# Tokens of the first feed-forward made during the last values of attention, its up-projections run five tiles ahead, GpSimd sharing the rounding, a layer norm per batch, and a second attention fused with the last feed-forward

## The chip, the cores and the metric

The program runs on one core of one Trainium2 chip. The metric is the time of one execution on the device, in microseconds (us). TensorE (PE) multiplies matrices, VectorE (DVE), ScalarE (ACT) and GpSimd (POOL) work elementwise, and SyncE (SP) issues most of the DMAs. Each engine runs its own instructions in order, and semaphores order the engines among each other.

## The reference, cut to what matters

Four batches of 256 tokens (eight tiles of 128 tokens, 512 wide) go through two layers. The context has 1601 rows for each batch.

```python
x = x + L0_xattn(layernorm(x), ctx)     # one head, 512 wide
x = x + L0_ffn(layernorm(x))            # below
x = x + L1_xattn(layernorm(x), ctx)     # 4 key/value heads x 8 query heads of 128
x = x + L1_ffn(layernorm(x))            # base + top-2 of 28 LoRA experts of rank 8
# L0_ffn
act_quant(x):  s = 127 / max|x| over the token;  round(x * s) clipped to int8, / s
weight_quant(w): ternary {-1, 0, 1} * mean|w|
h = act_quant(x) @ weight_quant(w_up).T          # 512 -> 2048
y = act_quant(relu(h)**2) @ weight_quant(w_down).T   # 2048 -> 512
```

The second attention takes as keys and values the context and the normalised tokens of the batch, 1857 in all ("latent" keys and values are those of the tokens). Nearly all products are made of three fp16 products (`mm3`: high by high, high by low, low by high), so that a tile that leaves PSUM is written twice: ACT writes the high half, DVE the rest.

## The kernel before, in words

The program is a row of blocks. At the end of a block all engines wait for each other.

`prepare` makes the weights of the first attention. `attention0` runs over the four batches, the last of them written out by itself. At the end of a batch come 13 value tiles (`("v", kt)`, kt = 0 to 12): PE multiplies, ACT writes the high half and DVE the low half into `vst` (`lo`, L735), SP stores them in four portions (`value_stores`, the last one in four DMAs by `last_values`). PE has two banks for this. In the last batch DVE also makes the first two tokens of the feed-forward between the value tiles (`quantised_token`, L128 to L135). The block ends when all stores have landed.

`ffn0` takes the eight token tiles one after the other. `up(n)` is 16 matmuls into banks 0 to 3, from which ACT writes `hr` (`relu`, four instructions; a bank is free for the next tile after it). DVE squares them and takes the maximum (`squares`, L1168), ACT scales and adds a large constant (`scale`, L1150), DVE takes it off again, which rounds (`integers`, L1185), SP issues two transposing DMAs (L1105) of 1024 columns, `down(n)` is 16 matmuls, and `result(n)` with the row moments closes the tile. `up` runs two tiles ahead of `down`, and `hr` has three buffers (R = 3). Token n + 2 is made between `squares(n)` and `integers(n)`.

`layer_norm_turned` is a block by itself, used twice: statistics of all eight tiles, one POOL power for all, then for each tile a normalisation on DVE, a turn on PE, and the two halves on ACT and DVE. SP issues the first loads of the next stage there.

`attention1` runs over 16 units (4 key/value heads by 4 batches) of 8 heads each, 128 steps. A step has two halves (q = 0, 1): scores on PE, row maximum on DVE, exponentials and high half of the weights on ACT, low half on DVE, transposes of both by SP; the weights of step G - 2 are multiplied with the values (`attend`), and the output of step G - 3 is projected (`project`). Four steps stand in front of a hardware loop, and the last 12 steps behind it.

`ffn1` loads its weights in the layer norm's block, turns them (`prep`, ten tiles), and then goes over the eight token tiles: `gates`, `base`, the choice of experts on DVE (`gated`), the turn of the gated values, the LoRA product, and the result.

Of the kernel before, what the change touches and what calls it, by code (L numbers as in the profile page):

```python
# [8 lines left out]
u32 = mybir.dt.uint32  # L9
# [73 lines left out]
def layer_norm_var(nc, chain, K, stats, s_var, moments):  # L83

    mv, ve, yh = stats
    for n in moments:
        last = row_moments(nc, K, n)
    if moments:
        chain(last)
    for n in range(NT):  # L90
        last = nc.vector.bn_aggr(mv[:, n, :], K["st"][:, n, :])
    chain(last)
    nc.vector.tensor_scalar(ve[:, :], mv[:, :, 1], EPS, None, ALU.add).then_inc(s_var, 1)


def layer_norm_inverse(nc, dve, chain, stats, s_var, s_pow):

    mv, ve, yh = stats
    dve.wait_ge(s_var, 1)
    dve.wait_ge(s_pow, 1)  # L100
    chain(nc.vector.tensor_tensor(yh[:, 1, :], yh[:, 0, :], yh[:, 0, :], ALU.mult))
    chain(nc.vector.tensor_tensor(yh[:, 1, :], yh[:, 1, :], ve[:, :], ALU.mult))
    chain(nc.vector.tensor_scalar(yh[:, 1, :], yh[:, 1, :], -0.5, 1.5, ALU.mult, ALU.add))
    nc.vector.tensor_tensor(yh[:, 2, :], yh[:, 0, :], yh[:, 1, :], ALU.mult).then_inc(s_var, 1)
    dve.wait_ge(s_var, 2)
# [8 lines left out]
def x_rows(K, n):  # L114
    return K["x"][:, n, :] if isinstance(n, int) else K["x"][:, bass.ds(n, 1), :].rearrange("p a d -> p (a d)")


def unit_of(nc, M, q):

    nc.vector.tensor_scalar(M["unit"][:, q:q + 1], M["sx"][:, q, 0:1], M["tot"][:, 0, 1:2], 1.0 / 127.0, ALU.mult,  # L120
                            ALU.mult).then_inc(M["unit_ready"], 1)


def quantised_token(nc, K, M, n, q, chain):

    mv, _, yh = M["f_stats"]
    xln, xq, sx = M["xln"], M["xq"], M["sx"]
    chain(nc.vector.tensor_scalar(xln[:, q, :], x_rows(K, n), mv[:, bass.ds(n, 1), 0:1].rearrange("p a c -> p (a c)"),  # L128
                                  yh[:, 2, bass.ds(n, 1)], ALU.subtract, ALU.mult))
    chain(nc.vector.tensor_reduce(sx[:, q, 0:1], xln[:, q, :], AX.X, ALU.max, apply_absolute_value=True))  # L130
    chain(nc.vector.tensor_scalar(sx[:, q, 0:1], sx[:, q, 0:1], EPS, None, ALU.max))
    chain(nc.vector.reciprocal(sx[:, q, 1:2], sx[:, q, 0:1]))
    chain(nc.vector.tensor_scalar(sx[:, q, 1:2], sx[:, q, 1:2], 127.0, None, ALU.mult))
    chain(nc.vector.tensor_scalar(xln[:, q, :], xln[:, q, :], sx[:, q, 1:2], MAGIC, ALU.mult, ALU.add))
    nc.vector.tensor_scalar(xq[:, q, :], xln[:, q, :], MAGIC, 127.0, ALU.subtract, ALU.min).then_inc(M["xq_ready"], 1)  # L135


TOKEN_CHAIN = 6
# [6 lines left out]
def build(nc, x, ctx4, Wq0, bq0, Wk0, bk0, Wup, Wdn, Wq1, Wk1, Wv1, Wo1, baseW, gateW, loraA, loraB, out):  # L145
# [5 lines left out]
    with ExitStack() as keep:  # L151
        def sbk(name, shape, dt):
# [11 lines left out]
            "part": sbk("ffn_part", [128, 2, NFP], fp32),  # L164
        }
        with ExitStack() as a:
# [10 lines left out]
                "nat": a.enter_context(nc.sbuf_tensor("ctx_nat", [128, 2, KT0, D], fp16)),  # L177
                "ctT": a.enter_context(nc.sbuf_tensor("ctx_T", [128, 2, KT0, DC, 128], fp16)),
                "loaded": [a.enter_context(nc.semaphore(f"ctx_loaded{j}")) for j in range(len(CUT0))],
                "turned": [a.enter_context(nc.semaphore(f"ctx_turned{j}")) for j in range(len(CUT0))],  # L180
                "vst": a.enter_context(nc.sbuf_tensor("v_stage", [128, 2, KVH, 4, 2, HD], fp16)),
                "xq": a.enter_context(nc.sbuf_tensor("xq", [128, QT, D], bf16)),
                "xqT": a.enter_context(nc.sbuf_tensor("xqT", [128, QT, DC, 128], bf16)),
                "x_turned": [a.enter_context(nc.semaphore(f"token_turned{i}")) for i in range(2)],
                "sx": a.enter_context(nc.sbuf_tensor("sxf", [128, QT, 3], fp32)),
                "unit": a.enter_context(nc.sbuf_tensor("unit", [128, QT], fp32)),
# [1746 lines left out]
```

## Time and profile before

| | us |
|---|---|
| median of 3 runs | 2375.52 (2362.98 to 2379.11) |
| the profiled execution, its own time | 2377.33 |
| its span, first to last instruction | 2375.5 |
| PE busy | 2214.9 (93%) |
| DVE busy | 1738.9 (73%) |
| ACT busy | 1308.1 (55%) |
| POOL busy | 475.4 (20%) |

Times in the rows are counted from the start of the span. The profiled execution took 1.8 us more than the median; its own time is 1.8 us more than its span. A share of busy time is a mean over stages that have different limits, so the stages are looked at one by one.

### The profile page before, as it was taken

How to read it: one execution, taken by the hardware profiler on the slowest of the kernel's cores; microseconds unless marked ns; L12 is line 12 of the kernel's file. 1: busy time of each engine (PE TensorE's matmuls, PEld its weight loads, DVE VectorE, ACT ScalarE, POOL GpSimd, SP SyncE). 2: the span in 40 equal slices, each digit the busy share in tenths (PEclk: the TensorE clock that was granted, in tenths of full speed). 3: DMA queues.
4: the chain of work that ended last, by engine and by line, in shares of the span. 5: the costliest groups of instructions: out<-in, count | busy, mean ns of one | idle time of the engine just before them, and what ended most of it. 6: DMA issues, size and time to landing. Idle time of an engine off the chain costs nothing. (4 is left out here: it accounts for less than half of the span.)

```text
span 2375.5 us, 40650 instructions
## 1 busy us (share of the span) xinstructions
PE 2214.9 (93%) x14826; PEld 1426.3 (60%) x14830; DVE 1738.9 (73%) x2663; ACT 1308.1 (55%) x1963; POOL 475.4 (20%) x851
## 2 busy tenths in 40 slices
PE   6998989797689999999999999899999999999978
PEld 3544444343357666666776666667666667667655
DVE  5554545356678887877888788788878878888866
ACT  3232323124366676766666666566766656666741
POOL 2888887500010000000000000000000100000000
PEclk8999999898899999999999999999999999999999
DMA  8787788743489999999999999999999999999971
GB/s 257 239 204 255 200 265 186 182 117 75 139 160 153 195 167 163 181 196 200 165 188 167 165 190 184 211 166 178 180 150 194 189 210 169 172 186 162 162 138 38
DMA packets 1164037, 421.62 MB, mean 177 GB/s; under 512 B 1115714, under 2 KB 1115714, under 8 KB 1163842
## 3 DMA queue, kind: packets, MB, share of 16 engines
q1 hardware_dynamic: 1150450, 381.21, 82.9%
q0 software_dynamic: 10240, 33.56, 4.5%
q10 hardware_dynamic: 3152, 4.20, 0.5%
q8 instruction: 129, 2.11, 0.4%
q14 instruction: 66, 0.54, 0.1%
HBM read 98.52 MB, written 45.63 MB: 61 GB/s over the span
## 5 line engine op out<-in xcount | busy, mean ns | idle before, releaser
L1367 ACT ACTIVATE weights<-ps,row_max 128x1024 f32<-128x1024 f32 (+1 forms) x512 | 525.3, 1031 | 397.3 <-DVE row_max L1438 397.3
L1436 DVE TENSOR_REDUCE row_max<-ps 128x1 f32<-128x1024 f32 (+1 forms) x512 | 552.0, 1120 | 205.4 <-PE ps L62 197.2
L1417 DVE SCALAR_TENSOR_TENSOR weights<-weights,row_sum 128x1857 f16<-128x1857 f32 x256 | 550.7, 2151 | 27.8 <-ACT weights L1373 27.5
L1373 ACT ACTIVATE weights<-weights,row_sum 128x1857 f16<-128x1857 f32 x256 | 473.1, 1848 | 138.2 <-DMA weightsT<-weights 97.3
L60 PE MATMUL ps<-weightsT,values 128*128 128x256 f16 x1792 | 488.4, 273 | 1.7 <-issue 1.7
L62 PE MATMUL ps<-weightsT,values 128*128 128x256 f16 x1792 | 488.4, 273 | 0.0
L61 PE MATMUL ps<-weightsT,values 128*128 128x256 f16 x1792 | 488.4, 273 | 0.0
L60 PE MATMUL ps<-keys,qT 128*128 128x512 f16 (+1 forms) x1024 | 372.8, 364 | 34.5 <-ACT weights L1367 25.7
L61 PE MATMUL ps<-keys,qT 128*128 128x512 f16 (+1 forms) x1024 | 372.1, 363 | 0.0
L62 PE MATMUL ps<-keys,qT 128*128 128x512 f16 (+1 forms) x1024 | 371.4, 363 | 0.0
L1342 POOL COPY weights<-weights 128x63 f16<-128x63 f16 x256 | 60.8, 237 | 1528.2 <-ACT weights L1373 1528.2
L60 PEld LDWEIGHTS ps<-weightsT,values 128*128 128x128 f16 x1792 | 175.1, 98 | 27.0 <-issue 2.8
L60 PEld LDWEIGHTS ps<-keys,qT 128*128 128x128 f16 x1024 | 100.3, 98 | 150.5 <-ACT weights L1367 23.4
L61 PEld LDWEIGHTS ps<-weightsT,values 128*128 128x128 f16 x1792 | 175.3, 98 | 23.9
L62 PEld LDWEIGHTS ps<-weightsT,values 128*128 128x128 f16 x1792 | 175.3, 98 | 20.3
L61 PEld LDWEIGHTS ps<-keys,qT 128*128 128x128 f16 x1024 | 101.2, 99 | 108.8 <-issue 4.4
L62 PEld LDWEIGHTS ps<-keys,qT 128*128 128x128 f16 x1024 | 100.4, 98 | 104.4 <-issue 4.1
L60 PE MATMUL ps<-xT,wq_s 128*128 (+1 forms) x512 | 140.4, 274 | 2.5 <-issue 1.6
L61 PE MATMUL ps<-xT,wq_s 128*128 (+1 forms) x512 | 140.4, 274 | 0.0
L62 PE MATMUL ps<-xT,wq_s 128*128 (+1 forms) x512 | 140.3, 274 | 0.0
L735 DVE SCALAR_TENSOR_TENSOR k_stage<-ps,k_stage 128x512 f16<-128x512 f32 (+1 forms) x64 | 35.9, 574 | 103.8 <-ACT k_stage L657 103.8
L60 PE MATMUL ps<-ctx_T,wk_split 128*128 128x512 f16 (+1 forms) x256 | 83.5, 345 | 29.0 <-DVE k_stage L735 10.7
(269 smaller groups left out, 3584.2 us busy)
## 6 DMA issues: line engine op xcount, KB each, us to landing
values<-v_scr SPq DMA_DIRECT2D x16, 832.0 KB, 5.8
k_scr<-k_stage SPq DMA_DIRECT2D x16, 801.0 KB, 7.4
keys<-k_scr SPq DMA_DIRECT2D x16, 801.0 KB, 5.9
ctx_raw<-in_ctx_dram SPq DMA_DIRECT2D x12, 1024.0 KB, 13.6
v_scr<-v_stage SPq DMA_DIRECT2D x12, 1024.0 KB, 5.2
wp_raw<-in_L_xattn_Wq_dram POOLq DMA_DIRECT2D x32, 256.0 KB, 4.6
fp_raw<-in_L_ffn_w_up_dram SPq DMA_DIRECT2D x16, 512.0 KB, 5.5
wq_scr<-wp_spl POOLq DMA_DIRECT2D x32, 256.0 KB, 4.9
```

The lines of the kernel that those rows point to most:

```text
L60: nc.tensor.matmul(out, a[0], b[0], start=start, stop=False)
L61: nc.tensor.matmul(out, a[0], b[1], start=False, stop=False)
L62: return nc.tensor.matmul(out, a[1], b[0], start=False, stop=stop)
L735: nc.vector.scalar_tensor_tensor(dst, src, scale, hi, ALU.mult, ALU.subtract).then_inc(done, 1)
L1342: nc.gpsimd.tensor_copy(hl[:, q, 0, NK:NKA], hl[:, q, 0, NK - LAST:NK - LAST + DUP]).then_inc(hi_packed, 1)
L1367: nc.scalar.activation(sc[:, q, o:o + w], scores_half(f), ACT.Exp, bias=mx[:, q, 2:3], scale=1.0 / (SQ * SX), accum_out=rs[:, q, f:f + 1]) ...
L1373: nc.scalar.activation(hl[:, q, 0, 0:NK], sc[:, q, :], ACT.Copy, scale=rs[:, q, 3:4]).then_inc(h_done, 1)
L1417: nc.vector.scalar_tensor_tensor(dst, src, scale, hi, ALU.mult, ALU.subtract).then_inc(done, 1)
L1436: last = nc.vector.reduce_max(mx[:, q, f:f + 1], scores_half(f), AX.X)
```

## The change

- The tokens of the first feed-forward are all made in the last batch of `attention0`. Token 0 stands ahead of the second half's `attended`; tokens 1 to 7 are cut in two (`token_scales`, `token_scaled`), one half behind each value tile (`half_token`). The last of their steps, the rounding, goes to POOL (`token_integers`). The statistics are made in two groups (tiles 0 to 5, and 6 and 7). The block no longer waits for the value stores.
- In `ffn0` five up-projections stand ahead of the first `down`, `hr` has five buffers, and `down(n)` stands ahead of `up(n + 5)`. DVE rounds 512 of 2048 columns and POOL 1536 (for the first and the last tile 1024 each). SP first issues the loads of the next stage's query weights and keys, and after the transposes of tile 1 the four loads of `loraB`. The layer norm of the second attention is made in there for batches 0 to 2, batch by batch. Batch 3's is made in the first four steps of the second attention.
- The second attention and the last feed-forward are one block. Its layer norm of tiles 0 to 3 and 4 and 5 is spread over the last 12 steps (`norms(k)`, k = 0 to 11), SP loads the weights there, and the turn of the weights, the first gates and `base(0)` stand between the last `attend`s and `project`s. Tiles 6 and 7 are normalised between the first tiles of the feed-forward.
- The first latent keys, latent values and query of the second attention have banks of their own (`WB`, `WB + 1`, `QB`), so that they don't wait for each other to be taken out.

```diff
 # attention0, SP, last batch
+                if b == NB - 1:
+                    tokens(0)
                 ffn_weights(b, 7)
+                if b == NB - 1:
+                    tokens(1, 2)
+                    value_stores(b, 0)
+                    tokens(3, 4)
+                    value_stores(b, 1)
+                    tokens(5, 6)
+                    value_stores(b, 2)
+                    value_stores(b, 3)
+                    tokens(7)
+                    return
...
-            for n, s in zip(V_STORES, v_stored):
-                sp.wait_ge(s, n * (NB + 1))
...
 # attention0, DVE, a value tile of the last batch
-                    if kt in (6, 8) and not more:
-                        q = kt // 8
-                        quantised_token(nc, K, M, q, q, tokens_chain)
-                        unit_of(nc, M, q)
+                    if not more:
+                        half_token(kt)
...
+def token_integers(nc, pool, M, n):
+    pool.wait_ge(M["tok_scaled"], n + 1)
+    if n >= 2:
+        pool.wait_ge(M["x_turned"][n % 2], 16 * (n // 2))
+    nc.gpsimd.tensor_scalar(M["xq"][:, n % 2, :], M["tok"], MAGIC, 127.0, ALU.subtract, ALU.min).then_inc(M["xq_ready"], 1)
...
 # ffn0
-    R = 3
+    R = 5
+    LEAD = 5
...
+            for n in range(NT):                                   # POOL
+                pool.wait_ge(scaled, n + 1)
+                if n >= 2:
+                    for k in range(2):
+                        pool.wait_ge(h_turned[n % 2][k], 16 * (n // 2))
+                nc.gpsimd.tensor_scalar(hb[:, n % 2, part(n):F], hr[n % R][:, part(n):F], MAGIC, 127.0, ALU.subtract,
+                                        ALU.min).then_inc(hb_pool, 1)
+                if n >= 5:
+                    norm_power(nc, pool, K, n - 5)
+            norm_power(nc, pool, K, NB - 1)
...
+            load_wq(sp, K, wq_scr, 0)                             # SP
+            load_keys(sp, K, k_scr, 0, 0)
...
+                if n == 1:
+                    for i in range(DC):
+                        sp.dma_start(K["lraw"][:, i], loraB[:, i * 128:(i + 1) * 128, :].rearrange("e p r -> p e r")
+                                     ).then_inc(K["lraw_loaded"], 16)
...
+            for n in range(LEAD):                                 # PE
+                up(n)
             for n in range(NT):
-                if n + 2 < NT:
-                    up(n + 2)
                 down(n)
+                if n + LEAD < NT:
+                    up(n + LEAD)
+                if n >= 3 and n % 2:
+                    turn(n - 3)
+                    turn(n - 2)
...
             for n in range(NT):                                   # DVE
-                squares(n)
...
                 result(n)
-                moments(n)
+                if n % 2:
+                    batch_var(n // 2)
+                if n >= 4 and n % 2 == 0:
+                    batch_low(n // 2 - 2)
+                if n >= 2 and n % 2 == 0:
+                    batch_norm(n // 2 - 1)
+                if n + LEAD < NT:
+                    squares(n + LEAD)
+                if n + LEAD - 1 < NT:
+                    integers(n + LEAD - 1)
+            batch_low(NB - 2)
...
 # attention1_ffn1, PE, the end
             project(NU - 1, GRP - 3)
-            for n in (2, 1):
-                attend(G - n, 1, GRP - n, range(KT1))
-                project(NU - 1, GRP - n)
...
+            attend(G - 2, 1, GRP - 2, range(KT1))
+            turn_weights()
+            project(NU - 1, GRP - 2)
+            pe.wait_ge(w_lo, len(prep))
+            gates(0)
+            gates(1)
+            attend(G - 1, 1, GRP - 1, range(KT1))
+            turn_gated(0)
+            base(0)
+            project(NU - 1, GRP - 1)
```

The order on SP from the end of the first attention to the start of the second. In it, L256 and L313 are the transposes of tokens, L1105 and L1213 those of the rounded squares, L589 and L659 the value stores. Before:

```order
L589 DMA v_scr<-v_stage 128x4x1024 x2
L256 DMA_TRANSPOSE xqT<-xq 128x4x128 x2
L589 DMA v_scr<-v_stage 128x4x1024
L579 DMA v_scr<-v_stage 65x4x128 x2
L580 DMA v_scr<-v_stage 63x4x128
L581 DMA v_scr<-v_stage 63x4x128
L410 UNCONDITIONAL_BRANCH
L1094 UNCONDITIONAL_BRANCH
L256 DMA_TRANSPOSE xqT<-xq 128x4x128
L1105 DMA_TRANSPOSE h_intT<-h_int 128x8x128 x2
```

And now:

```order
L651 DMA v_scr<-xT 63x4x128
L313 DMA_TRANSPOSE ctx_raw<-xq 128x4x128
L467 UNCONDITIONAL_BRANCH
L1203 UNCONDITIONAL_BRANCH
L137 DMA big<-wq_scr 128x8x1024
L142 DMA big<-k_scr 128x2x1602
L1213 DMA_TRANSPOSE h_intT<-h_int 128x8x128 x2
L1213 DMA_TRANSPOSE h_intT<-h_int 128x4x128
L1213 DMA_TRANSPOSE h_intT<-h_int 128x12x128
L1217 DMA big<-in_L_ffn_lora_B_dram 128x28x8 x4
L1213 DMA_TRANSPOSE h_intT<-h_int 128x4x128
L1213 DMA_TRANSPOSE h_intT<-h_int 128x12x128
```

The last token's transpose is the last instruction of the block, and four loads of `loraB` stand between the transposes of tiles 1 and 2. The order on POOL from the end of the first attention to the start of the second, before; L629 and L1664 are the powers of the two layer norms:

```order
L626 DMA wo_scr<-wp_spl 128x1024
L629 TENSOR_TENSOR yhf<-vef,mhalf 128x8
L410 UNCONDITIONAL_BRANCH
L1090 UNCONDITIONAL_BRANCH
L1092 MEMSET magic 128x1
L1070 UNCONDITIONAL_BRANCH
L1661 UNCONDITIONAL_BRANCH
L1664 TENSOR_TENSOR yhnc<-venc,mhalf 128x8
```

And now, in `ffn0` alone:

```order
L1191 MEMSET magic 128x1
L1197 TENSOR_SCALAR h_int<-h_relu 128x1024
L1197 TENSOR_SCALAR h_int<-h_relu 128x1536 x2
L1197 TENSOR_SCALAR h_int<-big 128x1536 x2
L1197 TENSOR_SCALAR h_int<-h_relu 128x1536
L113 TENSOR_TENSOR yhc<-vec,mhalf 128x2
L1197 TENSOR_SCALAR h_int<-h_relu 128x1536
L113 TENSOR_TENSOR yhc<-vec,mhalf 128x2
L1197 TENSOR_SCALAR h_int<-h_relu 128x1024
L113 TENSOR_TENSOR yhc<-vec,mhalf 128x2 x2
```

The roundings of tiles 6 and 7 stand behind the powers of the layer norms of batches 0 and 1.

## Rows read from the trace of the kernel before

**Rows 1.** Stretches: from:to, length, busy (x instructions) of PE, PEld, DVE, ACT, POOL; clock; DMA

```profile
616.00:624.00 8.00, 6.16 (x15) 2.15 (x16) 5.72 (x11) 2.09 (x1) 0.00 (x0) 0.57 0.38 73
...
644.00:655.00 11.00, 8.20 (x48) 5.74 (x48) 0.91 (x3) 1.15 (x3) 0.00 (x0) 0.50 0.34 123
...
700.00:2240.00 1540.00, 1512.29 (x10900) 1050.44 (x10899) 1268.71 (x1748) 1033.20 (x1476) 106.09 (x482) 0.99 1.00 179
```

**Rows 2.** DVE over time (start, us, what, idle before), last value tiles of attention

```profile
531.28 0.69 DVE L735 SCALAR_TENSOR_TENSOR v_stage<-ps,v_stage 128x512 f16<-128x512 f32 x1 [1.09 <-ACT v_stage L718]
531.88 0.54 DVE L128 TENSOR_SCALAR prob<-x_all,mvf,yhf 128x512 f32<-128x512 f32 x1
...
534.74 0.68 DVE L735 SCALAR_TENSOR_TENSOR v_stage<-ps,v_stage 128x512 f16<-128x512 f32 x1
...
541.63 0.69 DVE L735 SCALAR_TENSOR_TENSOR v_stage<-ps,v_stage 65x512 f16<-65x512 f32 x1 [1.95 <-ACT v_stage L718]
```

**Rows 3.** SP's queue over time (start, us of issuing)

```profile
545.58 0.41 SPq L581 DMA_DIRECT2D v_scr<-v_stage  x1
...
561.18 2.67 SPq L1105 DMA_TRANSPOSE h_intT<-h_int  x2
...
2303.87 12.18 SPq L1740 DMA_DIRECT2D b_raw<-in_L_ffn_lora_B_dram  x4
```

**Rows 4.** PE over time, matmuls of a kind merged

```profile
548.11 8.58 PE L1116 MATMUL ps<-up_T,xqT 128*128 128x512 bf16 x32 [7.21 <-PEq L410]
...
581.14 3.63 PE L1116 MATMUL ps<-up_T,xqT 128*128 128x512 bf16 x16 [1.88 <-DMA xqT<-xq]
...
644.35 0.37 PE L60 MATMUL ps<-xT,wk_split 128*128 128x256 f16 x1 [3.05 <-POOL weights L1337]
...
655.42 0.61 PE L60 MATMUL ps<-keys,qT 128*128 128x512 f16 x1 [0.94 <-DVE qT L1417]
```

**Rows 5.** DVE over time in the first feed-forward, one tile

```profile
590.12 2.29 DVE L1168 CUSTOM_DVE_ANT_0 h_relu<-h_relu 128x2048 f32<-128x2048 f32 x1
...
595.94 1.29 DVE L1185 TENSOR_SCALAR h_int<-h_relu 128x1024 bf16<-128x1024 f32 x2
...
598.54 2.29 DVE L1168 CUSTOM_DVE_ANT_0 h_relu<-h_relu 128x2048 f32<-128x2048 f32 x1
```

**Rows 6.** ACT over time in the first feed-forward

```profile
557.32 2.08 ACT L1150 ACTIVATE h_relu<-h_relu,magic,shf 128x2048 f32<-128x2048 f32 x1
...
573.34 1.47 ACT L1145 ACTIVATE h_relu<-ps,unit 128x512 f32<-128x512 f32 x2 [1.73 <-PE ps L1116]
```

**Rows 7.** POOL: shortest, median, longest ns of a line; a power over time

```profile
L618 POOL TENSOR_SCALAR wp_spl<-wp_raw x64: 1484/1488/2066, 48.3 to 447.0; 128x512 f16<-128x512 f32 x64
...
631.34 1.64 POOL L1664 TENSOR_TENSOR yhnc<-venc,mhalf 128x8 f32<-128x8 f32 x1 [83.16 <-DVE venc L93]
```

**Rows 8.** DMA issues from 540 to 640 us: operation, count, median us to landing

```profile
h_intT<-h_int SPq DMA_TRANSPOSE x16, 3.2
```

**Rows 9.** DVE over time, the row maxima of a late step of the second attention

```profile
2262.34 2.16 DVE L1436 TENSOR_REDUCE row_max<-ps 128x1 f32<-128x1024 f32 x2 [0.49 <-PE ps L62]
...
2268.63 2.16 DVE L1436 TENSOR_REDUCE row_max<-ps 128x1 f32<-128x1024 f32 x2 [0.94 <-PE ps L62]
...
2274.47 2.16 DVE L1436 TENSOR_REDUCE row_max<-ps 128x1 f32<-128x1024 f32 x2 [0.49 <-PE ps L62]
```

**Rows 10.** PE over time at the end: attend of step 126, weights, first gates

```profile
2286.39 0.27 PE L60 MATMUL ps<-weightsT,values 128*128 128x256 f16 x1
...
2320.29 1.94 PE L1782 MATMUL ps<-id,base_raw 128*128 128x128 f32 x16 [2.00 <-PEq L1643]
...
2327.16 0.28 PE L60 MATMUL ps<-ga_T,xT 128*128 128x252 f16 x1 [1.58 <-DVE b_T L1863]
```

**Rows 11.** PE over time: the turns of gated tiles 0 and 1

```profile
2332.35 0.38 PE L1826 MATMUL ps<-id,hg 128*112 128x128 f32 x2
...
2337.75 0.38 PE L1826 MATMUL ps<-id,hg 128*112 128x128 f32 x2
```

More of the change, by code:

```diff
@@ L80, in row_moments, with layer_norm_var @@
                               K["x"][:, bass.ds(n, 1), :].rearrange("p a d -> p (a d)"))
-def layer_norm_var(nc, chain, K, stats, s_var, moments):
+def layer_norm_var(nc, chain, K, stats, s_var, moments, rows=range(NT)):
     mv, ve, yh = stats
@@ L98, in layer_norm_inverse @@
     mv, ve, yh = stats
[L99 to L105, printed above, removed]
+    r = slice(rows[0], rows[-1] + 1)
+    dve.wait_ge(s_var, 2 * g + 1)
@@ new lines, in normalise, with norm_hi @@
+def normalise(nc, dve, K, n, out):
+    mv, _, yh = K["c_stats"]
+    if n >= 2:
+        dve.wait_ge(K["c_turned"], n - 1)
+    nc.vector.tensor_scalar(out, K["x"][:, n, :], mv[:, n, 0:1], yh[:, 2, n:n + 1], ALU.subtract,
+                            ALU.mult).then_inc(K["c_ready"], 1)
+def norm_hi(nc, act, K, n, turned):
+    act.wait_ge(K["c_turned"], n + 1)
+    nc.scalar.activation(K["xT"][:, 0, :, n * 128:(n + 1) * 128], turned.rearrange("p (c n) -> p c n", c=DC), ACT.Copy,
+                         scale=SX).then_inc(K["c_hi"], 1)
@@ L1455, in output, with final_moments, norm_var @@
                                                ALU.add).then_inc(wo_taken, 1)
-            def step(u, e, h, lags, more):
+            norms_chain, gates_chain = Chain(dve, n_chain), Chain(dve, g_chain)
+            def final_moments(*tiles):
+                for n in tiles:
+                    dve.wait_ge(wo_taken, QT + (NU - NB) * QT + n + 1)
+                    last = row_moments(nc, K, n)
+                norms_chain(last)
+            def norm_var(g):
+                n0, n1 = NORMS[g]
+                for n in range(n0, n1):
+                    last = nc.vector.bn_aggr(mv[:, n, :], K["st"][:, n, :])
+                norms_chain(last)
+                nc.vector.tensor_scalar(ve[:, n0:n1], mv[:, n0:n1, 1], EPS, None, ALU.add).then_inc(n_var, 1)
@@ L1458, in step @@
+            def step(u, e, h, lags, more, k=None):
                 G = u * GRP + h
@@ L1580, in project, with turn_norm @@
                         last.then_inc(wo_ready, 1)
-            def step(u, e, h, lags, more):
+            def turn_norm(n):
+                pe.wait_ge(n_ready, n + 1)
+                if 0 < n < NT - 2:
+                    pe.wait_ge(n_lo, n)
+                for i in range(DC):
+                    last = nc.tensor.transpose(norm_at[n][:, i * 128:(i + 1) * 128], xln[:, n % 2, i * 128:(i + 1) * 128],
+                                               K["id32"][:, :])
+                last.then_inc(n_turned, 1)
@@ L1585, in step @@
+            def step(u, e, h, lags, more, k=None):
                 G = u * GRP + h
@@ L1612, in step @@
                         latent_values(u + 1)
+                if k is not None:
+                    if k >= 0 and h < GRP - 1:
+                        pe.wait_ge(q_lo, G + 2)
+                    norms(k)
                 if lags >= 3:
```

853 lines of the change are left out of this document (486 added, 367 removed).

## The prediction

> **What bounds the kernel now.** I read first the table of stretches, to see which engine is full where. From 700 to 2240 us PE is busy 1512 of 1540 us at a clock of 0.99 [rows 1]: that is the second attention's loop, two thirds of the time, bound by PE. The order of instructions in its loop is the same in both kernels, so the change can move time only in three places: between the last values and the first scores (541 to 655 us), in the four steps in front of the loop and the 12 behind it, and in the end from 2286 us on. There I read each engine over time.
>
> In the first place PE does nothing from 541 until 548.11, then works in bursts, and the first scores start at 655.42 [rows 4]. In the feed-forward DVE is the bound: from one squaring to the next pass 8.42 us, and DVE does something in nearly all of it [rows 5]. Then comes a layer norm, and then a chain of latent keys, latent values and query, 11.1 us from 644.35 to 655.42, in which each waits for the one before to be taken out, all at the lower clock: 0.50 granted, 1.2 GHz [rows 1, 4]. In the last place PE ends the last attend and waits for projection, layer norm and weights until 2327.16, and then needs 5.40 us a tile [rows 10, 11].
>
> **Start of the feed-forward: no gain.** Before, the block ends after the value stores: the last is issued at 546.0 and PE starts at 548.11 [rows 3, 4]. Now the stores aren't waited for, but token 7 is the last thing. A token costs DVE 2.86 us, from 531.88 to 534.74 [rows 2]. Without the rounding it is about 2.7 in two halves, each 1.2 to 1.5, behind a value tile (0.69) of a period of 2.6, its 0.69 and 1.95 idle [rows 2]: 0.7 + 1.5 fits, and PE has a second bank besides. Behind the last value tile (542.3) stand both halves of token 7, to 545.2, then POOL's rounding of 512 columns, 1.49 [rows 7], to 546.7, and one transpose to issue, half of 2.67 [rows 3], to 548.0. The block starts at 548.2, as before. Token 0 delays `attended` by about 0.8, which the second bank hides; if it didn't, 0.8 us.
>
> **The feed-forward and its norms: 18.5 us gained.** The durations: relu 4 x 0.735 = 2.94 and scale 2.08 [rows 6], so ACT takes 5.0 a tile; `up` or `down` 3.6 with its last matmul's tail, 3.5 in a row [rows 4]; squares with its small ones 3.0 (from 590.12 to 595.94, less the token's 2.86), result and moments 1.3 to 1.4 (from 597.23 to 598.54), rounding 0.65 for 1024 columns [rows 5]; POOL 1.49 per 512 columns, so 4.5 for 1536 (a change to two operations isn't shown; between 3.9, if 0.3 of the 1.49 are fixed, which is an assumption, and 6.2, three times the longest row) and 1.64 for a power [rows 7]; a pair of transposes 2.7 to issue [rows 3] and 3.2 to land, counted from the issue of the second [rows 8].
>
> Relu 0 ends at 554, relus 1 to 4 at 557.4, 562.2, 567.1, 572.1, scales 0 to 3 at 559.4, 564.3, 569.2, 574.2. Tile 0 is rounded by 562.4 and turned by 566, so `down(0)` starts at 568, when `up(4)` is through. Tile 1 is rounded by POOL from 564.3 to 568.8 and its transposes are issued by 570.8. Behind them on SP stand the four loads of `loraB`. They took 12.18 us to issue before [rows 3], where nothing waited for it. Now the transposes of tile 2, rounded at 573.7, wait until 583 and land at 588. PE does `down(0)`, `up(5)`, `down(1)`, `up(6)` until 582, waits 6 us, and does `down(2)`, `up(7)`, `down(3)` to 598.5. Tile 4 can't be rounded before 588 either, since its buffer is that of tile 2: POOL rounds tile 4 to 592.5, tile 5 to 597, then makes the power of batch 0 to 598.7, for which DVE waits in `batch_norm(0)` with squares(7) queued behind it: 600.7, squares(7) 603.7, scale(7) 605.3. POOL's power of batch 1 waits for DVE's `batch_var(1)` (606.3) and the rounding of tile 7 waits behind it, until 610.9; it is turned at 614. PE in the meantime turned tiles 0 and 1 (601.4) and did `down(4)` and `down(5)` (608.4); tiles 2 and 3 come at 612.3, `down(6)` 615.8, `down(7)` 619.3. Result, variance, the turn and halves of tiles 4 and 5 and the last power end at 624.3. A gap of PE cost clock before: 0.57 granted between 616 and 624 [rows 1], so I add 0.5 to 2.5, and 0.3 for the block's end: the second attention starts at 625.8. Before it started at 644.35 [rows 4]: 18.5 gained.
>
> **The first chain: 2.4 gained.** Latent keys, values and query no longer wait for each other: three times 2.6 at the lower clock and one 0.94 are 8.7 against 11.1 [rows 4]. At the higher clock it would be 4.9 and the first scores faster by 2.5 too. PE stands still for about 4 us before it, as it did for 3.05 before with 0.50 behind that [rows 1, 4], so I take the lower clock; the other end is 6.3 more.
>
> **The first four steps: 4 lost.** DVE and ACT take turns there and PE waits for them, so what DVE gets more counts in full. Batch 3's norm adds 1.9 on DVE in one and 1.4 in the next, with ACT's and PE's parts between: 4, between 1 and 6.
>
> **The last 12 steps: 4.5 lost.** A step takes 12.13 us and DVE has 1.43 of slack in it [rows 9]. The norm adds 1.2 to 1.8 on DVE in each of 11, which nearly fits, and turns of 0.5 on PE in six (16 such matmuls took 1.94 at the higher clock [rows 10]): 3, on an engine with no slack, and 1.5 for what spills. Between 3 and 12. The seven loads of weights stand between the transposes on SP, 0.41 each by the store's row [rows 3]: nothing if SP has that much room in a step, 2.9 in all if not, within the range.
>
> **The end: 21.0 gained.** From 2286.39 [rows 10] on, with matmuls of 256 and 512 columns at 0.108 and 0.216: attend 4.7 (2291.1); the weights, 6.9 from 2320.29 to 2327.16 [rows 10] and 0.5 for ACT, which first takes out the attend (2298.5), the projection in there; two gates 2.6 (2301.1); attend 4.7 (2305.8); gated turn and base 3.0, projection 1.3 (2310.1); tile 0 5.2, tile 1 with two norm turns 6.6, tile 2 5.6: tile 3 starts at 2327.5. Before it did at 2332.35 + 3 x 5.40 = 2348.55 [rows 11]. What follows is the same work. What hides the 18 us of layer norm and the weights is now PE's own work; tiles 6 and 7 are ready by 2328, and `gates(6)` is far behind that.
>
> **The sum.** 18.5 + 2.4 - 4 - 4.5 + 21.0 = 33.4 us. The profiled execution took 2377.33: 2343.9. The median is 1.8 less: 2342. A measurement of this kernel tells about 1%, 24 us, from no change: faster means below 2351.8.
>
> **Rivals.** (1) The loads of `loraB` don't hold SP. Before, the loads of the other weights were issued just ahead of them, and part of the 12.18 us may be waiting for these. Now the loads of keys and query weights are done by then. By the same working with the transposes of tile 2 landing at 578, the block ends at 615.3, 9 us sooner, with no gap to cost clock, 2: 2331. For it speaks that nothing else loads; against it that the load is cut by its own pattern into pieces of eight numbers, whoever is ahead. (2) POOL is slow beside DVE. Its longest row is 2.07 us against 1.49 [rows 7]. With 6.2 a rounding, tiles 4, 5 and 7 push the end to 629: 2347.
>
> This case's rows show POOL's same instruction between 1.48 and 2.07 us [rows 7]. The Trainium skill, "GPSIMD Engine Reference", Specifications, says that GpSimd shares its SBUF interfaces with VectorE and contends with DVE instructions that have two SBUF inputs or run in a 2-port mode; the squaring reads two. By that rule this rival would be the likelier case, and the time 2347 instead of 2342.
>
> (3) The norms don't fit into the last steps, because each turn on PE waits for DVE and the next query for the bank: 12 lost instead of 4.5, and 6 instead of 4 in front: 2352. (4) Slower: the rounding on POOL takes over from all. With p us for 1536 columns the block ends near 559 + 7.3 p + 17. At p = 4.5 that is hidden behind the rest; the whole gain is eaten when it ends at 658, at p = 11.2, 2.5 times the row's rate. A subtract and minimum on POOL would have to cost 3.7 per 512 columns where a multiply costs 1.49; at 5 per 512 columns, p = 15 and the time is 2404. (5) The change doesn't do what it says: the tokens run into `attended` and the value tiles and PE waits in each of 13, 1 us: 2355.
>
> **Chances.** Forecast 0.42 (2342, itself 2333 to 2350), rival 1 0.25, rival 2 0.17, rival 3 0.07, rival 5 0.04, rival 4 0.05. The range takes in rival 1 with the higher clock (2325) and reaches past rivals 3 and 5: 2323 to 2357. Faster by over 1%: 0.42 x 0.95 + 0.25 + 0.17 x 0.8 + half of rival 3, about 0.8; within 1%: 0.14; slower: rival 4 and a rest, 0.06.
>
> **What would show it.** PE starts `up(0)` at 548 and the second attention at 626, with a gap of some 6 us ahead of `down(2)` and the transposes of tile 2 issued behind 12 us of loads. POOL's 1536 columns take 4.5 us. The first scores come 20 to 21 us sooner than before, the loop's steps take as long as before, steps 116 to 127 are 4.5 us longer together, and PE is without a gap of over 2 us from 2286 to the end. I am wrong if a step of the loop takes another time, if POOL takes over 6 us, or if the end is bound by DVE instead of PE.

## The result and the profile after

The changed kernel takes 2333.75 us (median of 5 runs, 2333.13 to 2335.98), the one before 2369.70 in the same comparison (2362.98 to 2379.11): a ratio of 0.984 (95% interval 0.982 to 0.986). The forecast was 2342.

To see where the time went, the same eight events are read from a profile of every kernel: V, ACT's instruction on the last value tile of the first attention (65 rows); U, PE's first `up`; L, PE's first latent keys; S, its first scores; K, SP's last load of keys in the loop; A, PE's `attend` of step 126; and the end of the span. The table has the time of V and the stretches between, in us. The second profile of either kernel was taken later, to see what chance does.

| | V | V to U | U to L | L to S | S to K | K to A | A to end | span |
|---|---|---|---|---|---|---|---|---|
| before | 541.0 | 7.1 | 96.2 | 11.1 | 1449.4 | 181.6 | 89.1 | 2375.5 |
| before, second | 527.1 | 7.2 | 98.4 | 8.6 | 1452.5 | 181.6 | 93.6 | 2368.9 |
| after | 524.1 | 9.2 | 87.1 | 7.1 | 1453.6 | 183.9 | 66.9 | 2331.9 |
| after, second | 525.3 | 9.1 | 86.1 | 6.6 | 1448.9 | 183.9 | 66.9 | 2326.7 |

V and the stretch from S to K move by chance in both kernels. The others repeat within 2.5 us, but for the end of the kernel before (4.5). So 14 of the 44 us between the two first spans are chance. Of these, 8.6 come from a stall of six transposes in the first profile of before, and 4.0 stood already ahead of them. SP over time in the two profiles of before:

```profile
400.53 28.00 SPq L236 DMA_TRANSPOSE ctx_T<-ctx_nat  x6
```

```profile
396.55 19.41 SPq L236 DMA_TRANSPOSE ctx_T<-ctx_nat  x6
```

PE over time in the feed-forward after, to be read beside [rows 4] (start, duration, in brackets the idle time ahead and what ended it):

```profile
533.30 10.02 PE L1228 MATMUL ps<-up_T,xqT 128*128 128x512 bf16 x32 [9.27 <-PEq L467]
...
565.72 3.61 PE L1228 MATMUL ps<-up_T,ctx_raw 128*128 128x512 bf16 x16 [0.71 <-ACT h_relu L1271]
571.98 0.81 PE L1239 MATMUL ps<-ctx_raw,h_intT 128*128 128x512 bf16 x3 [2.65 <-DVE x_all L1315]
...
581.04 3.62 PE L1239 MATMUL ps<-ctx_raw,h_intT 128*128 128x512 bf16 x16
595.49 1.97 PE L1248 MATMUL ps<-id,prob 128*128 128x128 f32 x8 [10.84 <-DVE prob L120]
...
615.58 1.11 PE L1248 MATMUL ps<-id,prob 128*128 128x128 f32 x8 [0.69 <-DVE prob L120]
620.42 0.37 PE L60 MATMUL ps<-xT,wk_split 128*128 128x256 f16 x1 [3.72 <-issue]
```

The gap was forecast ahead of `down(2)`, for DMAs, as 6 us. It is 2.65 there, and the large one, 10.84 us, stands ahead of the first turn and waits for DVE. What DVE and POOL do then (the same view of these engines; `h_int` is the rounded tile):

```profile
562.91 0.42 DVE L1310 TENSOR_SCALAR h_int<-h_relu 128x512 bf16<-128x512 f32 x1
...
566.22 4.83 DVE L1310 TENSOR_SCALAR h_int<-big 128x512 bf16<-128x512 f32 x1
...
575.44 4.83 DVE L1310 TENSOR_SCALAR h_int<-big 128x512 bf16<-128x512 f32 x1
580.18 0.73 DVE L1315 SCALAR_TENSOR_TENSOR x_all<-ps,shf,x_all 128x512 f32<-128x512 f32 x1
580.95 0.69 DVE L79 BATCH_NORM_STATS2 row_moments<-x_all 128x6 f32<-128x512 f32 x1
...
589.32 5.34 DVE L104 TENSOR_SCALAR yhc<-yhc 128x2 f32<-128x2 f32 x1
```

```profile
565.09 5.68 POOL L1197 TENSOR_SCALAR h_int<-big 128x1536 bf16<-128x1536 f32 x1 [3.69 <-ACT big L1276]
573.42 6.56 POOL L1197 TENSOR_SCALAR h_int<-big 128x1536 bf16<-128x1536 f32 x1 [2.66 <-DMA h_intT<-h_int]
580.06 5.42 POOL L1197 TENSOR_SCALAR h_int<-h_relu 128x1536 bf16<-128x1536 f32 x1
...
589.26 5.38 POOL L1197 TENSOR_SCALAR h_int<-h_relu 128x1536 bf16<-128x1536 f32 x1 [2.28 <-ACT h_relu L1276]
```

The same DVE instruction takes 0.42 us where POOL is idle, and 4.83 where it meets POOL's of 1536 columns: it ends at 571.05, POOL's at 570.77. Two numbers in 128 partitions take 5.34, until POOL ends at 594.64. What reads PSUM (L1315) or makes moments (L79) is not held at 580. "Busy" in such a row is standing. POOL itself takes 5.4 to 6.6 us, not the 4.5 that three times [rows 7] gave; the 6.56 began while DVE was squaring (572.47 to 574.76), and is itself held by it in part.

Two stretches after (busy time of PE, weight loads, DVE, ACT and POOL, then granted clock, DMA share and GB/s):

```profile
580.00:596.00 16.00, 5.16 (x25) 2.40 (x24) 15.59 (x24) 3.67 (x4) 12.19 (x3) 0.72 0.29 66
...
620.40:627.50 7.10, 6.15 (x49) 4.98 (x49) 1.28 (x3) 1.15 (x3) 0.00 (x0) 0.70 0.88 312
```

The clock is 0.70 in the first chain, where [rows 1] had 0.50. The second profile of before had 0.82 there, and its chain took 8.6 us instead of 11.1. SP at the block's end and in the feed-forward, beside [rows 3]:

```profile
526.91 0.58 SPq L659 DMA_DIRECT2D v_scr<-xT  x1
527.53 1.42 SPq L649 DMA_DIRECT2D v_scr<-xT  x2
529.00 1.27 SPq L650 DMA_DIRECT2D v_scr<-xT  x1
530.31 1.05 SPq L651 DMA_DIRECT2D v_scr<-xT  x1
531.40 1.20 SPq L313 DMA_TRANSPOSE ctx_raw<-xq  x1
...
558.96 7.71 SPq L1217 DMA_DIRECT2D big<-in_L_ffn_lora_B_dram  x4
```

Token 7's transpose (531.40) comes behind the four stores of the last tile, and the loads of `loraB` take 7.71 us, not 12.18. At the end, PE beside [rows 10, 11]:

```profile
2264.99 0.27 PE L60 MATMUL ps<-weightsT,values 128*128 128x256 f16 x1
2269.79 1.91 PE L1983 MATMUL ps<-id,wk_split 128*128 128x128 f32 x16
...
2274.89 0.38 PE L60 MATMUL ps<-big,oT 128*128 128x512 f16 x1
2276.63 0.28 PE L60 MATMUL ps<-ga_T,xT 128*128 128x252 f16 x1 [0.28 <-DVE weightsT L1845]
2279.23 0.27 PE L60 MATMUL ps<-weightsT,values 128*128 128x256 f16 x1
2284.03 0.38 PE L2023 MATMUL ps<-id,weights 128*112 128x128 f32 x2
```

PE has no gap over 0.28 us from 2264.99 to the end, where before it stood between attend, norm and weights. The weights take 5.1 us (2269.79 to 2274.89). Tile 3 starts 40.0 us after A (2304.99); the forecast had 41.1.

### The profile page after: what moved, and what is told of

It is laid out like the page before. It is cut to its first block, busy times and chain, and to the rows that moved or that the text cites. A ratio compares the mean times of both kernels' runs of the same rounds, so it can differ in the third digit from the quotient of the medians.

```text
span 2331.9 us, 40700 instructions
## 1 busy us (share of the span) xinstructions
PE 2204.9 (95%) x14826; PEld 1422.1 (61%) x14830; DVE 1756.8 (75%) x2677; ACT 1302.6 (56%) x1963; POOL 540.7 (23%) x873
## 4 chain that ended last, share of the span: by engine, by line
PE 64%; issue 2%; DVE 2%; SPq 2%; DMA 2%; ACT 1%; DVEq 0%; POOL 0%; ACTq 0%
PE ps L60 21%; PE ps L61 21%; PE ps L62 21%; DMA weightsT<-weights 2%; SPq L1471 2%; DVE row_max L1676 1%; ACT weights L1570 1%; PE ps L1932 1%; PE ps L1931 1%; ACT weights L1576 0%; SPq L1474 0%; DVE row_max L1678 0%; PE ps L1955 0%; DVE weightsT L1845 0%; PE ps L2023 0%
## 5 line engine op out<-in xcount | busy, mean ns | idle before, releaser
L60 PE MATMUL ps<-big,qT 128*128 128x512 f16 (+2 forms) x1152 | 413.1, 361 | 36.5 <-ACT weights L1570 25.5
L61 PE MATMUL ps<-big,qT 128*128 128x512 f16 (+2 forms) x1152 | 412.3, 360 | 0.0
L62 PE MATMUL ps<-big,qT 128*128 128x512 f16 (+2 forms) x1152 | 411.4, 360 | 0.0
L60 PEld LDWEIGHTS ps<-big,qT 128*128 128x128 f16 x1152 | 112.7, 98 | 162.8 <-ACT weights L1570 24.8
L61 PEld LDWEIGHTS ps<-big,qT 128*128 128x128 f16 x1152 | 113.6, 99 | 118.8 <-issue 4.6
L62 PEld LDWEIGHTS ps<-big,qT 128*128 128x128 f16 x1152 | 112.9, 98 | 115.7 <-issue 4.3
L61 PE MATMUL ps<-xT,big 128*128 (+1 forms) x512 | 140.2, 274 | 1.6 <-issue 1.6
L60 PE MATMUL ps<-xT,big 128*128 (+1 forms) x512 | 140.5, 274 | 0.0
L62 PE MATMUL ps<-xT,big 128*128 (+1 forms) x512 | 140.0, 273 | 0.0
L695 POOL TENSOR_SCALAR wp_spl<-wp_raw 128x512 f16<-128x512 f32 x64 | 99.7, 1558 | 16.3 <-DMA wq_scr<-wp_spl 5.4
```

The source lines that it names most:

```text
L60: nc.tensor.matmul(out, a[0], b[0], start=start, stop=False)
L61: nc.tensor.matmul(out, a[0], b[1], start=False, stop=False)
L62: return nc.tensor.matmul(out, a[1], b[0], start=False, stop=stop)
L695: nc.gpsimd.tensor_scalar(wspl[:, s, 0, :], wraw[:, s, :], SW, None, ALU.mult).then_inc(w_hi, 1)
```

## The experiments

Two theories stood against each other for the feed-forward, which gave 9 to 12 us instead of 18.5. A: POOL's instruction holds DVE's. B: POOL is only slow, and tiles wait for it. A third had the `loraB` loads.

**Chance.** Both kernels were run again as they are: `again_before` 2370.69, `again_after` 2328.55.

> The kernel before, unchanged, for a second profile. In its first profile the last values of the first attention came at 541.0 us, in the changed kernel's at 524.1, though nothing ahead of it but the last batch was changed; 12 of the 17 us lie in one stall, where six transposes of the context took 28.0 us on SP instead of 15.9. Theory (chance of the run): this profile shows that stall shorter or elsewhere, the last values come between 524 and 541, and the span moves with them, between 2358 and 2376. Rival (the code of the first attention makes it, in every run): the same stall, 541 again.

> The changed kernel, unchanged, for a second profile. If the first attention's length is chance, the last values end somewhere between 524 and 541 us and the span is 2332 plus the difference. If it is the code's doing, 524 again and a span of 2332.

V came at 527.1 in the kernel before: the stall was chance, not code. But the span was 2368.9, since its other stretches were longer (table). V in the changed kernel, 525.3, fits chance and code alike. In the eleven profiles of the changed kernel and its variants V lies between 523.4 and 530.1, in the three with the code of before between 527.1 and 541.0, so a few us of V may still be the change's; that isn't settled.

**All rounding on DVE.** `round_dve`, 2318.34 us (ratio to before 0.977, 0.972 to 0.982).

```diff
-                nc.gpsimd.tensor_scalar(hb[:, n % 2, part(n):F], ...).then_inc(hb_pool, 1)
 # integers(n), DVE; part(n) = 1024
+                nc.vector.tensor_scalar(hb[:, n % 2, part(n):F], ...).then_inc(hb_pool, 1)
```

> The changed kernel with the rounding of the feed-forward all on DVE, in two instructions of 1024 columns a tile; POOL keeps only the four powers. Theory A (an instruction of POOL holds DVE's instructions from SBUF to SBUF until it is through): DVE's rounding of 512 columns took 4.83 us where POOL was at work and 0.42 where it was not. The held time adds up to some 25 us in the block; DVE gets 7 us more of its own work. No DVE instruction over 2.4 us is left, the block is bound by PE's 7.2 us a tile, and latent keys start some 73 us after up(0) instead of 87: 14 us faster than the changed kernel, between 10 and 20, 2316 to 2324. Theory B (POOL is only slow, and the long records of DVE are something else, its own waits or ACT's traffic): the long records stay, DVE gets 7 us more, and the time is within 4 us of the changed kernel.

U to L is 70.8 us, 15 to 16 less, though DVE has more to do. Its lines and PE over time:

```profile
L1306 DVE TENSOR_SCALAR h_int<-h_relu 128x1024 bf16<-128x1024 f32 x6 | 4.1, 687 | 0.0
L1304 DVE TENSOR_SCALAR h_int<-h_relu 128x1024 bf16<-128x1024 f32 x6 | 4.1, 686 | 0.0
```

```profile
577.83 3.62 PE L1233 MATMUL ps<-ctx_raw,h_intT 128*128 128x512 bf16 x16
582.09 1.11 PE L1242 MATMUL ps<-id,prob 128*128 128x128 f32 x8 [0.64 <-DVE prob L120]
...
593.80 1.11 PE L1242 MATMUL ps<-id,prob 128*128 128x128 f32 x8 [2.78 <-DVE prob L120]
```

No instruction of DVE is held in the feed-forward, and the 10.84 us gap is 0.64. B expected no change and is out for DVE's long rows. But B's second half, that tiles also waited for POOL, isn't tested by this run: both causes leave together. The next one parts them.

**POOL work that nobody waits for.** `idle_pool`, 2344.62 us (0.987, 0.982 to 0.992): `round_dve` with

```diff
+                pool.wait_ge(scaled, n + 1)
+                pool.wait_ge(idle_set, n + 1)
+                nc.gpsimd.tensor_scalar(idle_out[:, :], idle_in[:, :], MAGIC, 127.0, ALU.subtract, ALU.min
+                                        ).then_inc(idle_set, 1)   # 128x1280, tiles of its own
```

> The kernel with all rounding on DVE, and beside it one instruction of POOL a tile that nobody waits for: the same subtract and minimum, 128x1280 from a tile of its own to a tile of its own, released by the same event as DVE's rounding. It leaves every dependency of the feed-forward as it is. Without it the block from up(0) to the latent keys took 70.8 us. Theory A (a POOL instruction holds DVE's): such an instruction takes some 4.5 us, DVE's rounding of 1024 columns takes about 5 instead of 0.7 in each of the 8 tiles, 8 x 4 = 32 us of DVE time, of which about 10 find room: the block takes 85 to 100 us, 15 to 28 slower than without. Theory B (what POOL cost was that tiles waited for its rounding): nobody waits for this work, 71 us, no change.

U to L went from 70.8 to 92.5 us, 21.7 longer, for eight instructions on data of their own. DVE and POOL over time:

```profile
549.78 4.25 DVE L1310 TENSOR_SCALAR h_int<-h_relu 128x1024 bf16<-128x1024 f32 x1
553.95 4.99 DVE L1312 TENSOR_SCALAR h_int<-h_relu 128x1024 bf16<-128x1024 f32 x1
```

```profile
548.84 4.64 POOL L1198 TENSOR_SCALAR idle_out<-idle_in 128x1280 bf16<-128x1280 f32 x1 [10.08 <-ACT h_relu L1276]
553.64 4.76 POOL L1198 TENSOR_SCALAR idle_out<-idle_in 128x1280 bf16<-128x1280 f32 x1 [0.16 <-POOL idle_out L1198]
```

That shows A: nothing that DVE does here waits for POOL's result, and its instruction still ends half a microsecond behind POOL's. One path between them is left, the norm's powers, which stand on POOL behind this work; the first of them runs at 593.71, long after these rows, and DVE has no idle time over 0.15 us between 549 and 618.

**The sharing alone, in the kernel before.** `before_shared`, 2397.84 us (1.010, 1.006 to 1.014), slower than before.

```diff
 # ffn0 of the kernel before: POOL
+                nc.gpsimd.tensor_scalar(hb[:, n % 2, 512:F], hr[:, n % R, 512:F], MAGIC, 127.0, ...)
 # DVE keeps 0:512, the transposes are cut at 512
```

> The kernel before with one part of the change alone: of each tile's rounding DVE keeps 512 columns and POOL takes 1536 (the transposes are cut at the same place). In the kernel before the block from up(0) to the latent keys is bound by DVE, 8.4 us a tile, and took 96.2 and 98.4 us. Theory A: DVE is spared 0.97 us a tile but held some 4.4 in each, 8 tiles: 110 to 125 us, 15 to 28 slower than before. Theory B (POOL is slow but doesn't hold DVE): 8 us less for DVE, some of it given back for later transposes: 90 to 98 us, 0 to 7 faster than before.

U to L is 124.3 us, 26 to 28 longer. The tokens' rounding there meets POOL too: 428 ns in the kernel before, now a mean of 2109 for six, of which two took 5.47 us:

```profile
L135 DVE TENSOR_SCALAR xq<-prob 128x512 bf16<-128x512 f32 x6 | 12.7, 2109 | 0.2
```

So the sharing by itself costs, and what the feed-forward gained in the changed kernel came from its other parts. How much of the 26 to 28 is DVE's standing and how much POOL's slower rounding, this run doesn't part.

**How long POOL's instruction is.** `pool_512`, 2324.94 us (0.981, 0.977 to 0.984).

```diff
 def part(n):
-            return 1024 if n in (0, NT - 1) else 512
+            return 1536
```

> The changed kernel with POOL rounding 512 columns of each tile and DVE 1536, instead of 1536 and 512 (1024 and 1024 in the first and last tile). The block from up(0) to the latent keys took 87.1 and 86.1 us in the changed kernel and 70.8 with none on POOL. Theory (a DVE instruction that meets a POOL instruction stands until that is through, so the price goes with POOL's length): POOL's instruction takes 1.9 us as for the tokens, DVE's rounding beside it about 1.9 instead of 1.0, eight times 1 us or less, most of it in DVE's room: 71 to 76 us. Rival (sharing costs by the count of instructions or by the semaphores, whatever their length): 83 to 87 us.

U to L is 68.8 us, against 70.8 to 72.0 in three profiles with no rounding on POOL, while its median is 6.6 above that of `round_dve`; so it is no worse in the feed-forward, and that it is better isn't shown. And here A as I had put it is wrong: DVE's rounding isn't held for a shorter time, it isn't held at all. POOL, and DVE, over time:

```profile
559.99 2.36 POOL L1197 TENSOR_SCALAR h_int<-big 128x512 bf16<-128x512 f32 x1 [1.94 <-ACT big L1276]
...
573.00 4.32 POOL L1197 TENSOR_SCALAR h_int<-h_relu 128x512 bf16<-128x512 f32 x1
```

```profile
560.94 0.95 DVE L1310 TENSOR_SCALAR h_int<-big 128x1536 bf16<-128x1536 f32 x1
...
572.93 2.29 DVE L1298 CUSTOM_DVE_ANT_0 h_relu<-h_relu 128x2048 f32<-128x2048 f32 x1
```

DVE's 1536 columns take 0.95 inside POOL's 2.36. The other way round there is a hold: POOL's instruction, 1.92 elsewhere, takes 4.32 where it meets the squares. In the changed kernel the first tile's 1024 columns on POOL (546.11 to 549.85) didn't hold DVE either:

```profile
547.05 0.76 DVE L1310 TENSOR_SCALAR h_int<-h_relu 128x1024 bf16<-128x1024 f32 x1
```

These roundings start 0.9 us into POOL's. Other DVE instructions, at other moments of POOL's short ones, were held there. From the second profile of the changed kernel, DVE and POOL (1024 columns):

```profile
605.25 0.83 DVE L104 TENSOR_SCALAR yhc<-yhc 128x2 f32<-128x2 f32 x1
602.42 3.63 POOL L1197 TENSOR_SCALAR h_int<-h_relu 128x1024 bf16<-128x1024 f32 x1
```

The two numbers take 0.83 us, 0.17 where POOL is idle, and end with POOL's instruction. The first profile of the kernel before has it too, in the first attention, beside a POOL multiply of 512 columns (DVE, POOL):

```profile
376.68 1.14 DVE L805 TENSOR_SCALAR fp_tern<-fp_raw,tot 128x1024 bf16<-128x1024 f32 x1
376.67 1.62 POOL L618 TENSOR_SCALAR wp_spl<-wp_raw 128x512 f16<-128x512 f32 x1
```

L805 has a median of 0.75 us. Nor does every DVE instruction stand until POOL is through: beside POOL's 555.97 to 561.39 in the changed kernel the squaring of 556.10 took 6.13 and ended at 562.23, 0.84 behind POOL, though it needs 2.29 by itself.

So in these runs POOL's instructions of 1280 and 1536 columns held DVE for up to 5.2 us, and those of 512 and 1024 held the roundings of the feed-forward not at all, but the two instructions above for 0.4 and 0.7 us. POOL's length matters: the same 1024 columns of DVE, begun 0.94 us into POOL's, took 0.76 beside 1024 columns (547.05) and 4.25 beside 1280 (549.78). Whether the moment at which DVE's begins decides beside the short ones, or the kind of instruction, isn't parted; the rule stays open. The Trainium skill, "SBUF — State Buffer", section "SBUF: two separate sides", says that the shared ports go to whichever starts first, a GpSimd instruction or a DVE instruction in a 2-port mode or (where GpSimd's reads SBUF) with two SBUF inputs, for the whole instruction, and the other fully blocks. DVE's roundings beside 1280 and 1536 columns agree, and so does POOL's 4.32 behind the squares. The roundings of 0.95 and 0.76 us inside POOL's 512 and 1024 columns don't, nor does the squaring of 556.10, and the measurement decides.

**The loads of loraB.** `lora_late`, 2337.47 us (0.984, 0.980 to 0.989).

```diff
-                if n == 1:
+                if n == NT - 1:
                     for i in range(DC):
                         sp.dma_start(K["lraw"][:, i], loraB[...])
```

> The changed kernel with the four loads of loraB issued behind the last tile's transposes instead of behind tile 1's. They stood on SP for 7.7 us, from 559.0 to 566.7, while tile 2 was rounded at 563.3. Theory A (DVE, held by POOL, sets the pace): down(2) comes up to 3.5 us sooner, but the later tiles wait for rounding anyway, and the latent keys start 0 to 3.5 us sooner: 2330 to 2334. Rival C (the loads are what cost the forecast gain of the feed-forward): 6 to 9 us faster, 2325 to 2328.

U to L is 85.6 us, 0.5 to 1.5 less. The loads aren't what the forecast gain was lost to. Its total is no faster: in its profile V came at 530.1, 6 us later than in the changed kernel's first.

**Three up-projections ahead.** `lead_3`, 2328.36 us (0.981, 0.977 to 0.985): `round_dve` with

```diff
-    LEAD = 5
+    LEAD = 3
```

> The kernel with all rounding on DVE and three up-projections ahead of the first down-projection instead of five (batch 0's low halves move behind squares and rounding, since ACT has them behind scale(7)). Theory: five ahead covers POOL's slow rounding; with DVE's fast one the engine that bounds is the same either way, and the block takes 71 us as with five, give or take 3. Rival: the lead itself is the gain over before, since squares wait for nothing then; with three the block takes 6 to 12 us longer, 77 to 83.

U to L is 82.2 us, 11.4 longer than with five: the rival, not my theory. So the lead, with the order of the norm's low halves that had to move with it, is worth 11 us once DVE isn't held. PE waits for DVE and the transposes:

```profile
552.14 6.16 PE L1233 MATMUL ps<-ctx_raw,h_intT 128*128 128x512 bf16 x16 [3.82 <-DMA h_intT<-h_int]
...
600.79 1.94 PE L1242 MATMUL ps<-id,prob 128*128 128x128 f32 x8 [5.42 <-DVE xT L132]
```

Part of the second is the order of the low halves; the two aren't parted.

**The norm behind the steps.** `norms_after`, 2358.73 us (0.994, 0.992 to 0.996).

```diff
 # norms(k) for k >= 0 taken out on PE, ACT and DVE; PE behind the last attend:
+            project(NU - 1, GRP - 1)
+            for n in range(NT - 2):
+                turn_norm(n)
+            pe.wait_ge(n_lo, NT - 2)
+            gates(0)
+            gates(1)
```

> The changed kernel with the last layer norm of tiles 0 to 5 taken out of the last 12 steps and put behind the last attend and projection (and the first gates with it); the weights are still turned between the last attends, loads and block are as in the changed kernel. Measured in the changed kernel: last loop marker to attend(126) 183.9 us (181.6 before), attend(126) to the end 66.9 (89.1 and 93.6 before). Theory (the end is shorter because the norm is hidden in the steps): the steps get their 2.3 us back, and the end grows by six tiles' moments, variance, power and turns, 14 to 20 us: 12 to 18 slower than the changed kernel. Rival (it is the one block and the weights turned beside the attends that shorten the end): the end grows by 5 at most, and the time is within 3 us.

K to A is 181.5, so the norm cost the last steps 2.4 us. A to end is 92.9, 26.0 more, against 14 to 20 expected. The rival had 5 and is out: with one block and turned weights but the norm behind the steps, the end is as long as before. PE over time:

```profile
2292.37 1.11 PE L1943 MATMUL ps<-id,wv_split 128*128 128x128 f32 x4 [5.41 <-DVE wv_split L1719]
2307.86 0.39 PE L60 MATMUL ps<-ga_T,xT 128*128 128x252 f16 x1 [1.42 <-DVE xT L1724]
```

A wait of 5.4 for the statistics and 15.5 for six turns, 2.6 each, with ACT and DVE between; behind it PE waits 1.6 for the choice of experts of tile 0. What is left, 3.5 us, fits PE's lower clock: 0.60 granted from 2287.00 to 2307.86 and 0.93 from there to 2335.00, where the changed kernel has 1.00 to its end.

**The start, and the best kernel.** Three kernels on top of `round_dve`: `tokens_dve` 2316.47 (0.974, 0.970 to 0.979), `stores_later` 2319.50 (0.977, 0.973 to 0.981), `turns_later` 2314.13 (0.974, 0.971 to 0.977).

```diff
 # tokens_dve, token_scaled: the tokens' rounding on DVE instead of POOL
+    nc.vector.tensor_scalar(M["xq"][:, n % 2, :], tok, MAGIC, 127.0, ...).then_inc(M["xq_ready"], 1)
 # stores_later: and in the last batch
                     value_stores(b, 2)
-                    value_stores(b, 3)
                     tokens(7)
 # turns_later: and on PE in ffn0
-                if n >= 3 and n % 2:
-                    turn(n - 3)
-                    turn(n - 2)
+                if n >= 4 and n % 2 == 0:
+                    turn(n - 4)
+                    turn(n - 3)
```

> All rounding of the feed-forward on DVE, and the tokens' rounding in the first attention on DVE too (POOL took 1.92 us for each). In the changed kernel up(0) starts 9.1 us after the last value tile, before 7.1; there the last thing on SP is the transpose of token 7, behind the four last value stores. Theory (SP's queue sets the start): POOL was done with token 7 1.2 us before SP came to it, so nothing changes: 9.1 us, and the time is that of round_dve, within 3 us. Rival (POOL's 1.92 us set it): 7.5 us or less.

> As tokens_dve, and the four stores of the last value tile issued at the head of the feed-forward's own list on SP, behind token 7's transpose instead of ahead of it; nothing reads them until the second attention. They took 3.8 us of SP. Theory (SP's queue): up(0) follows the last value tile by 7.0 to 7.6 us instead of 9.1, since DVE needs some 4.5 us for token 7, its transpose 1.2, and the block's change the rest: 1.5 to 2 us faster. Rival: the block's end is bound by something else than SP, 9 us as before.

> As stores_later, and the norm's turns on PE one down-projection later (tiles 0 and 1 behind down(4), 2 and 3 behind down(6), 4 and 5 behind down(7)): in round_dve PE waited 0.6, 2.8 and 0.7 us for DVE ahead of its three pairs of turns. Expected: the first two waits go, the third stays or grows to 1.5, since DVE's last normalising comes late: the block from up(0) to the latent keys takes 67 to 70 us instead of 70.8. In all the best of the kernels: 2312 to 2316, 18 to 22 us faster than the changed kernel and 55 to 60 than the one before. Rival: DVE is as full as PE in the second half and what PE gains it waits for at the end: 71.

V to U is 9.1, then 7.6, then 6.1. The first step refutes what I expected: POOL's 1.92 us did count. Counted from V, SP turns token 6 1.5 us sooner, starts the four stores 0.6 sooner, and is through with them in 2.9 us instead of 3.8. The second step gives another 1.5, and the 6.1 is below the 7.0 to 7.6 that I expected for it. In `turns_later` U to L is 67.6, in reach of the forecast. Its median is 4 below that of `round_dve` where the stretches say 6.2; V and the loop hide such sums, and `stores_later`, whose V to U is 3 us shorter than that of `round_dve`, has the higher median. What is sure is that all of them beat the changed kernel, the last by some 20 us (19.6 by the medians).

## Why the prediction came out as it did

The time lay in the range and 8 us below the forecast, and the direction was right. Not every step was. By the table, with the means of the two profiles of each kernel:

| term | forecast | measured |
|---|---|---|
| start of the feed-forward | 0 | -2.0 |
| feed-forward and norms | 18.5 | 10.7 |
| first chain | 2.4 | 3.0 |
| first steps | -4 | +0.9 |
| last 12 steps | -4.5 | -2.3 |
| end | 21.0 | 24.4 (22.2 by the first profiles) |
| sum | 33.4 | 34.7 |

- **Feed-forward: the step that failed.** "POOL 1.49 per 512 columns, so 4.5 for 1536" was too low (5.4 to 6.6), and the sum let DVE go on beside it. DVE stood for about 4.4 us in each of its three long roundings, and again at the squares, the variance and the power. Rival 2 had POOL slow and priced it at 5 us on the whole; no case had DVE held. The rule of the Trainium skill that the prediction names ("GPSIMD Engine Reference", Specifications) points at that pair of engines; what it could mean for DVE's own instructions was left unpriced. One of POOL's roundings (6.56) passed the 6 us that the prediction named as a sign that it is wrong. From up(0) to the latent keys the forecast had 77.6 us (548.2 to 625.8); it took 86.6, and 70.8 without POOL's share.
- **loraB.** 7.71 us of SP instead of 12.18, and behind a slower rounding they cost 1 us at most (`lora_late`). Rival 1 had its condition, loads that hold SP less, but not its gain.
- **Start.** "Token 7 is the last thing" was right, but one queue was left out: SP was busy with the four stores until 531.36, and POOL's rounding took 1.92, not 1.49. Two us were lost.
- **First chain.** The clock was the uncertain part, and it came between my two ends: 0.70 where I took 0.50. Part of the 3.0 depends on the clock of the profiles compared. Between the two second ones, 8.6 at 0.82 and 6.6 at 0.76, 2.0 can't be the clock's.
- **First steps.** From S to the second load of keys, 113.0 and 112.9 after, 113.6 and 114.1 before. Batch 3's norm fits into waits that are there anyway. The 4 us counted it in full.
- **Last steps.** DVE's share, moments and normalising, cost nothing; the 1.43 us of slack [rows 9] took it. PE's turns cost 0.42 a step, near the 0.5 reckoned: PE over time, scores of the steps with a turn, then without.

```profile
2164.34 0.38 PE L60 MATMUL ps<-big,qT 128*128 128x512 f16 x1
...
2176.90 0.38 PE L60 MATMUL ps<-big,qT 128*128 128x512 f16 x1
...
2226.72 0.38 PE L60 MATMUL ps<-big,qT 128*128 128x512 f16 x1
...
2238.86 0.38 PE L60 MATMUL ps<-big,qT 128*128 128x512 f16 x1
```

  12.56 us and 12.14: the 1.5 for what spills and the SP loads was not needed.
- **End.** Right in its mechanism: `norms_after` gives nearly all of it back. The weights took 5.1 where I had 7.4. The kernel before varies here (89.1, 93.6) with the clock, 0.99 granted in its last 55 us and 0.89 in the last 60 of the second profile.
- **The base.** The sum was right within 1.3 us only because the miss of 8 in the feed-forward met better first and last steps and a better end. That is luck. Of the 8 us between forecast and median, 5.8 are the base: the kernel before is 2369.7 in the comparison, not 2375.5.

## What to carry to other kernels

Before work goes from a full VectorE to GpSimd, ask not only how slow GpSimd is but whether VectorE stands while it works: look for the same VectorE instruction with two durations. The trace of the kernel before had one, 1.14 and 0.75 us for the same 1024 columns. Here GpSimd's share cost nothing in the feed-forward with 512 columns in an instruction (68.8 us, against 70.8 with none) and 15 to 16 us with 1536 (86 to 87); whether a long one cut in pieces would do as well wasn't tried. A norm or any row of short dependent steps at the end is worth spreading over steps in front of it, even where each costs PE 0.4 us. And take a second profile of the kernel before, ahead of adding up differences.

## What the runs showed of the hardware that I had not expected

- A POOL subtract and minimum from fp32 to bf16 took 1.92 us for 512 columns, 3.63 for 1024, 4.52 for 1280 and 5.37 for 1536 at the shortest, and 4.32, 3.75, 5.70 and 6.56 at the longest, with a squaring of DVE running when it began; a multiply of 512 took 1.49.
- POOL's instructions of 1280 and 1536 columns held DVE's from SBUF to SBUF until their end, even one of two columns (5.34 us), and not those that read PSUM (0.73) or make moments (0.69). The squaring got going before their end (6.13, ending 0.84 behind).
- POOL's of 512 and 1024 columns didn't hold DVE's rounding that began 0.9 us into them (0.95 and 0.76 us), but did hold other DVE instructions (1.14 us instead of 0.75 beside 512, 0.83 instead of 0.17 beside 1024). DVE's squares held POOL's (4.32 instead of 1.92).
- The same six transposes took 19.4 and 28.0 us of SP in two runs of one kernel, and the loop (S to K) between 1448 and 1457 us over the fourteen profiles. The cause of either is open.
